# Attention and mixture of experts in one kernel: another order on five engines

## Chip, cores, metric

One core of a Trainium2 chip runs the whole kernel. The metric is the device time of one launch in microseconds (us), median of several runs, against the kernel before on the same chip.

## What is computed

The input x has 8 batches of 512 tokens with 128 channels. The output is x plus an attention without softmax plus a mixture of 12 experts, both of them on the layer-normalised x:

```python
xn = _layernorm(x)
# attention, per batch
q, k, v = (gelu(xn @ W1 + b1) @ W2 + b2 for each of q, k, v)
scores = tril(q @ k.T / sqrt(128 * 256))
a = layernorm(scores @ v) * ln_w + ln_b
# feed-forward
ys = geglu(xn @ Ws1 + bs1) @ Ws2 + bs2              # shared, 128 -> 2*256 -> 128
top_val, top_idx = top_k((xn @ Wr + br) / 1.5, 2)   # 2 of 12 experts per token
w = softmax(top_val)
yr = sum over the 2 of w * (geglu(xn @ We1 + be1) @ We2 + be2)   # 128 -> 2*384 -> 128
out = x + a + ys + yr
```

## The kernel before

The program writes one list of instructions per engine by hand (TensorE or PE, vector or DVE, scalar or ACT, GpSimd or POOL, and the sync engine SP that issues DMAs). Each list runs in the order in which it is written; semaphores (`wait_ge`, `then_inc`) hold an instruction until others are done. No scheduler moves anything, so the place of a call in the list is the order.

It goes through these stages.

1. **Front**, m = 0 to 23: three items (q, k, v) for each of 8 batches, b = m // 3, n = m % 3. `hidden(m)` is the first layer (three matmuls of high and low parts), `gelu(m)` on ACT fills `h_sb`, `second(m)` is the second layer, `evac(m)` on ACT copies q or k out of PSUM, `values(b)` on DVE copies v. `transposes(b)` makes the transposed input, `a_out(b)` on ACT copies it twice (`s_all`, `xT_hi`), `a_low(b)` on DVE or POOL makes the low part `xT_lo`. `a_normal` is split between DVE and ACT. `logits`, `choose`, `ranks`, `place`, `lean_of` and `weights` find for each token the two experts, its slot and its weight, in five groups of batches. POOL then scatters the rows to slots in DRAM, 64 indirect DMAs (`push`).
2. **Shared FFN**, b = 0 to 7: `shared_up` (four groups of three matmuls), `shared_gate` on ACT, `shared_product` on DVE, `shared_down`, `add_shared` on DVE. `assign()` and `assign_rows()` on DVE work out which expert each of the 43 tiles of 256 slots belongs to and where its rows start; SP loads weights and rows by these numbers, and tile 0's rows only when all scatters have landed.
3. **Front attention** of batches 0 to 2: `diag`, `left`, `rest` on PE compute score blocks, `scores_diag` (DVE), `scores_left`, `scores_rest` (ACT) copy them, `attend` multiplies by v, `attention_out` (ACT) copies the result, `attention_stats` (DVE) takes its statistics.
4. **Expert tiles**, j = 0 to 42: `weight_high(j)` on ACT and `weight_low(j)` on DVE split tile j's weights into a high and a low part; `slot_transposes(j)` on PE, `rows_high(j)` on ACT and `rows_low(j)` on DVE do the same for its rows. `expert_up(j, c)`, c = 0 to 2, waits for both low parts (semaphore `e_lo`) and runs six matmuls; `expert_gate` on ACT and `expert_act` on DVE make the product, `expert_down(j - 1, c)` on PE is the second layer of the tile before, `expert_rows` on DVE and `weigh_rows` on ACT finish its rows, and POOL scatters them (`scatter_rows`). The attention of batches 3 to 5 is put between tiles by tables: `DIAG_AT[j]` gives the batch whose `diag` follows tile j, `LEFT_AT`, `REST_AT`, `ATTEND_AT` and `STATS_AT` are one to four tiles later. `MOMENTS_AT` and `SHIFT_AT` give the tile of the normalisation's numbers for a set of three batches, `NORMAL_AT`, `ADD_AT` and `BIAS_AT` those of its use.
5. **Tail**: attention of batches 6 and 7, the last scatters, the sum of all parts, the stores.

Of the kernel before, what the change touches and what calls it, by code (L numbers as in the profile page):

```python
# [21 lines left out]
BATCH, SEQ, D = 8, 512, 128  # L22
# [5 lines left out]
CS, CR = HS // P, HR // P  # L28
# [26 lines left out]
WARM = 80  # L55
LEAN_AT = {5: 1, 11: 2, 16: 3, 21: 4}

# [7 lines left out]
FRONT = 3  # L65
DIAG_AT = {3: 3, 10: 4, 17: 5}
LEFT_AT = {j + 1: b for j, b in DIAG_AT.items()}
REST_AT = {j + 2: b for j, b in DIAG_AT.items()}
ATTEND_AT = {j + 3: b for j, b in DIAG_AT.items()}
STATS_AT = {j + 4: b for j, b in DIAG_AT.items()}  # L70
SETS = ((0, 1, 2), (3, 4, 5), (6, 7))
MOMENTS_AT = {2: 0, 23: 1}
SHIFT_AT = {5: 0, 26: 1}

# [41 lines left out]
def block_kernel(nc, x, first_consts, route_consts, last_consts, bias_cols, bias_rows, w1, w2, ws1, ws2, expert1, expert2,  # L116
# [15 lines left out]
    with ctx:  # L132
# [272 lines left out]
        def _(act):  # L405
# [54 lines left out]
            for m in range(ITEMS):  # L460
                b, n = m // 3, m % 3
                if m + 1 < ITEMS:
                    gelu(m + 1)
                if m == 0:
                    a_normal(2)
                    lean_of(0)
                if n < 2:
                    evac(m)
                if n == 1 and b + 2 < BATCH:
                    a_out(b + 2)  # L470
                if m in LEAN_AT:
                    lean_of(LEAN_AT[m])
                if n == 2 and b + 3 < BATCH:
                    a_normal(b + 3)
                if m == ITEMS - 7:
                    act.wait_ge(shared_in, 32)
                    nc.scalar.activation(ws1_hi[:, :], ws1_sb[:, :], ACT.Copy).then_inc(ws1_high, 1)
# [42 lines left out]
            scores_rest(2, 6)  # L520
            attention_out(2, 7)

# [27 lines left out]
            weight_high(0)  # L550
            rows_high(0)
            for j in range(EXPERT_TILES):
                if j + 1 < EXPERT_TILES:
                    weight_high(j + 1)
                expert_gate(j, 0)
                if j + 1 < EXPERT_TILES:
                    rows_high(j + 1)
                expert_gate(j, 1)
                if j >= 2:
                    weigh_rows(j - 2)  # L560
                expert_gate(j, 2)
                if j in LEFT_AT:
# [19 lines left out]
        def _(dve):  # L582
# [249 lines left out]
            for b in range(BATCH):  # L832
                shared_product(b, 0)
                if b == 0:
                    assign()
                elif b == 1:
                    assign_rows()
                shared_product(b, 1)
                if b:
                    add_shared(b - 1)  # L840
                if b == BATCH - 2:
                    scores_diag(0, 6)
# [29 lines left out]
            weight_low(0)  # L872
            attention_stats(0)
            attention_stats(1)
            attention_stats(2)
            rows_low(0)
# [53 lines left out]
        def _(pe):  # L930
# [85 lines left out]
            for m in range(ITEMS):  # L1016
                b, n = m // 3, m % 3
                if m + 2 < ITEMS:
                    hidden(m + 2)
                if m == 0:  # L1020
                    pe.wait_ge(cast, 1)
                    ranks(0)
                elif m == 10:
                    ranks(2)
                second(m)
                if n == 1 and b + 2 < BATCH:
# [87 lines left out]
            shared_down(BATCH - 1)  # L1114
            attend(2, 7)

# [6 lines left out]
            def expert_up(j, c):  # L1123
                m, u = CR * j + c, j % 2
                if c == 0:
                    pe.wait_ge(e_lo, 2 * j + 2)
                if m == CR:
                    pe.wait_ge(c_out, FRONT)
# [19 lines left out]

            pe.wait_ge(x_add, BATCH)
            pe.wait_ge(c_out, 2)  # L1150
            slot_transposes(0)
            for j in range(EXPERT_TILES):
                for c in range(CR):
# [5 lines left out]
                if j in DIAG_AT:  # L1159
                    pe.wait_ge(c_out, DIAG_AT[j])  # L1160
                    diag(DIAG_AT[j], 3)
                if j in LEFT_AT:
# [77 lines left out]
```

## Time and profile before

| | |
|---|---|
| median of 3 runs | 329.38 us (328.98 to 329.83) |
| profiled execution, its own time | 330.08 us |
| its span in the profile | 328.3 us |
| busy: PE, DVE, ACT, POOL | 305.3, 229.7, 204.8, 168.4 us |

The profiled execution is 0.7 us above the median. A busy time is the sum of an engine's instructions; what an engine waits for stands in the lists of waits, and where in the timeline.

### The profile page before, as it was taken

How to read it: one execution, taken by the hardware profiler on the slowest of the kernel's cores; microseconds unless marked ns; L12 is line 12 of the kernel's file. 1: busy time of each engine (PE TensorE's matmuls, PEld its weight loads, DVE VectorE, ACT ScalarE, POOL GpSimd, SP SyncE). 2: the span in 40 equal slices, each digit the busy share in tenths (PEclk: the TensorE clock that was granted, in tenths of full speed). 3: DMA queues.
4: the chain of work that ended last, by engine and by line, in shares of the span. 5: the costliest groups of instructions: out<-in, count | busy, mean ns of one | idle time of the engine just before them, and what ended most of it. 6: DMA issues, size and time to landing. Idle time of an engine off the chain costs nothing.

```text
span 328.3 us, 7019 instructions
## 1 busy us (share of the span) xinstructions
PE 305.3 (93%) x2255; PEld 275.8 (84%) x2255; DVE 229.7 (70%) x660; ACT 204.8 (62%) x455; POOL 168.4 (51%) x171
## 2 busy tenths in 40 slices
PE   8799999999999949999999999999999999999790
PEld 8667776678899939999898989999998999999640
DVE  5988775686453157865985698869988888775266
ACT  3577677633323236776868687868888888785230
POOL 3567867777776000572444344444864446766220
PEclk9989999999999998999999999999999999999996
DMA  7914543114587300565774576758787777841498
GB/s 210 278 36 145 180 149 123 51 51 136 140 241 300 101 0 0 169 211 189 224 230 159 184 227 225 227 158 272 242 239 228 234 231 247 260 160 44 144 385 262
DMA packets 40532, 59.85 MB, mean 182 GB/s; under 512 B 5360, under 2 KB 24432, under 8 KB 40272
## 3 DMA queue, kind: packets, MB, share of 16 engines
q1 hardware_dynamic: 35696, 49.44, 49.3%
q0 software_dynamic: 4800, 9.97, 8.4%
q8 instruction: 17, 0.28, 0.4%
q14 instruction: 19, 0.16, 0.2%
HBM read 45.24 MB, written 15.17 MB: 184 GB/s over the span
## 4 chain that ended last, share of the span: by engine, by line
PE 68%; DVE 12%; ACT 8%; issue 5%; DMA 3%; POOL 2%; SPq 0%; DVEq 0%; ACTq 0%
PE bank L1143 13%; PE bank L934 10%; PE bank L935 9%; PE bank L936 9%; PE bank L1059 4%; PE bank L1000 4%; PE bank L1085 4%; PE bank L1064 4%; DVE xT_lo L849 3%; ACT qT_all L505 3%; PE bank L1120 2%; PE bank L983 2%; DVE wide L860 2%; PE bank L1192 2%; ACT xT_hi L528 2%
## 5 line engine op out<-in xcount | busy, mean ns | idle before, releaser
L373 POOL DMA_INDIRECT result<-h_sb,wide x86 | 87.5, 1017 | 108.1 <-ACT h_sb L545 93.7
L934 PE MATMUL bank<-xT_hi 128*128 128x256 f32 x258 | 84.2, 326 | 7.1 <-DVE xT_lo L854 6.6
L539 ACT ACTIVATE gate_sb<-bank,down 128x256 f32<-128x256 f32 x129 | 61.0, 473 | 30.4 <-PE bank L936 26.1
L1143 PE MATMUL bank<-down,wide 128*128 128x128 f32 x516 | 78.1, 274 | 0.0
L367 POOL DMA_INDIRECT slot_x<-wide,slot x64 | 62.6, 978 | 23.8 <-issue 18.1
L860 DVE SCALAR_TENSOR_TENSOR wide<-bank,down,gate_sb 128x256 f32<-128x256 f32 x129 | 60.6, 478 | 18.2 <-ACT gate_sb L539 17.1
L936 PE MATMUL bank<-xT_hi,xT_lo 128*128 128x256 f32 x258 | 73.2, 284 | 0.0
L935 PE MATMUL bank<-xT_lo,xT_hi 128*128 128x256 f32 x258 | 73.2, 284 | 0.0
L1143 PEld LDWEIGHTS bank<-down,wide 128*128 128x128 f32 x516 | 68.1, 191 | 0.0
L934 PEld LDWEIGHTS bank<-xT_hi 128*128 128x128 f32 x258 | 49.6, 192 | 9.7 <-DVE xT_lo L854 9.7
L849 DVE TENSOR_TENSOR xT_lo<-up,xT_hi 128x768 fp32r<-128x768 f32 x43 | 41.0, 954 | 22.8 <-ACT xT_hi L528 22.7
L935 PEld LDWEIGHTS bank<-xT_lo,xT_hi 128*128 128x128 f32 x258 | 49.7, 193 | 0.1
L936 PEld LDWEIGHTS bank<-xT_hi,xT_lo 128*128 128x128 f32 x258 | 49.3, 191 | 0.0
L528 ACT ACTIVATE xT_hi<-up 128x768 fp32r<-128x768 f32 x43 | 36.1, 838 | 2.9 <-DMA up<-in_expert 2.9
L545 ACT ACTIVATE h_sb<-h_sb,wide 128x128 f32<-128x128 f32 x86 | 29.5, 393 | 1.1 <-DVE h_sb L868 1.1
L484 ACT ACTIVATE gate_sb<-bank,bcol 128x512 f32<-128x512 f32 x16 | 11.0, 689 | 20.9 <-PE bank L936 19.4
L1064 PE MATMUL bank<-qT_all,kT_all 128*128 128x128 f32 (+2 forms) x112 | 19.8, 320 | 0.0
L1085 PE MATMUL bank<-v_all,s_all 128*128 128x128 f32 x160 | 19.1, 275 | 0.2 <-ACT s_all L495 0.2
L1085 PEld LDWEIGHTS bank<-v_all,s_all 128*128 128x128 f32 x160 | 18.4, 192 | 0.6 <-issue 0.6
L726 DVE SCALAR_TENSOR_TENSOR shared_act<-bank,bcol,gate_sb 128x512 f32<-128x512 f32 x16 | 11.9, 750 | 9.6 <-ACT gate_sb L484 9.4
L868 DVE TENSOR_TENSOR h_sb<-bank,down 128x256 f32<-128x256 f32 x43 | 17.8, 413 | 0.5 <-PE bank L1143 0.5
L854 DVE TENSOR_TENSOR xT_lo<-bank,xT_hi 128x256 fp32r<-128x256 f32 x43 | 17.7, 412 | 0.0
(117 smaller groups left out, 486.7 us busy)
## 6 DMA issues: line engine op xcount, KB each, us to landing
up<-in_expert SPq DMA_DIRECT2D x43, 384.0 KB, 3.3
down<-in_expert SPq DMA_DIRECT2D x43, 259.0 KB, 3.6
wide<-slot_x SPq DMA_DIRECT2D x43, 132.0 KB
wide<-result SPq DMA_DIRECT2D x8, 512.0 KB, 7.7
out<-x_all SPq DMA_DIRECT2D x8, 256.0 KB, 3.4
slot_x<-in_pads SPq DMA_DIRECT2D x12, 132.0 KB
x_all<-in_x SPq DMA_DIRECT2D x3, 512.0 KB, 6.1
wide<-wide SPq DMA_DIRECT2D x3, 512.0 KB, 5.3
```

The source lines that it names most:

```text
L367: nc.gpsimd.indirect_dma_start(slot_x, bass.IndirectOffsetOnAxis(ap=slot[:, k, t:t + 1], axis=0), wide[k][:, t, :], None).then_inc(pushed[ ...
L373: nc.gpsimd.indirect_dma_start(result, bass.IndirectOffsetOnAxis(ap=xs_sb[j % ROW_RING][:, s, D:D + 1].bitcast(u32), axis=0), ys_sb[:, j % ...
L528: nc.scalar.activation(e1_hi[j % 2], e1_sb[k][:, :], ACT.Copy).then_inc(e_whi, 1)
L539: nc.scalar.activation(egate[:, m % 4, :], bank[UP_BANKS[m % 4]][:, 0:SLOTS], ACT.Gelu, bias=e2_sb[j % WEIGHT_RING][:, CR + c:CR + c + 1]) ...
L849: nc.vector.tensor_tensor(e1_lo[j % 2], e1_sb[j % WEIGHT_RING][:, :], e1_hi[j % 2].bitcast(fp32), ALU.subtract).then_inc(e_lo, 1)
L860: nc.vector.scalar_tensor_tensor(eact[:, j % 2, c, :], bank[UP_BANKS[m % 4]][:, SLOTS:2 * SLOTS], e2_sb[j % WEIGHT_RING][:, c:c + 1], egat ...
L934: mm(dst, w_high, x_high, start=True, stop=False)
L935: mm(dst, w_high, x_low, start=False, stop=False)
L936: return mm(dst, w_low, x_high, start=False, stop=True)
L1064: return mm(to, kT_all[:, b * SEQ + j * P:b * SEQ + (j + 1) * P], qT_all[:, b * SEQ + i * P:b * SEQ + (i + n) * P], start=True, stop=True)
L1085: last = mm(bank[at][:, i * D:(i + 1) * D], s_all[:, b % 2, block_at(j, i):block_at(j, i) + P], v_all[:, b * TPB + j, :], start=(j == 0), ...
L1143: last = mm(bank[u][:, s * D:(s + 1) * D], eact[:, u, c, s * P:(s + 1) * P], e2_sb[j % WEIGHT_RING][:, W_DOWN + c * D:W_DOWN + (c + 1) * D ...
```

## The change

The order of the lists changes, and some waits with it; no work is added or removed.

- On PE, `slot_transposes(0)` goes ahead of `attend(2, 7)`, and waits for one shared sum fewer; `ranks(0)` goes behind `second(0)`.
- On ACT, `attention_out(2, 7)` goes behind tile 0's splits; the gelu of the next batch's q goes ahead of `evac` of k; the last `lean_of` is one item later; `weigh_rows` is one gate earlier.
- On DVE, the statistics of batches 0 to 2 go from between the splits of tile 0 into tiles 0 to 2; `assign` and `assign_rows` go behind both products (and `add_shared`) of their batch.
- Batch 3's attention, the first moments and the first shift come one tile later.

```diff
--- before.py
+++ after.py
@@ -53,7 +53,7 @@
 EG = E * GT
 ITEMS = 3 * BATCH
 WARM = 80
-LEAN_AT = {5: 1, 11: 2, 16: 3, 21: 4}
+LEAN_AT = {5: 1, 11: 2, 16: 3, 22: 4}
 
 WEIGHT_RING = 5
 ROW_RING = 8
@@ -63,14 +63,14 @@
 
 
 FRONT = 3
-DIAG_AT = {3: 3, 10: 4, 17: 5}
+DIAG_AT = {4: 3, 10: 4, 17: 5}
 LEFT_AT = {j + 1: b for j, b in DIAG_AT.items()}
 REST_AT = {j + 2: b for j, b in DIAG_AT.items()}
 ATTEND_AT = {j + 3: b for j, b in DIAG_AT.items()}
-STATS_AT = {j + 4: b for j, b in DIAG_AT.items()}
+STATS_AT = {0: 0, 1: 1, 2: 2, **{j + 4: b for j, b in DIAG_AT.items()}}
 SETS = ((0, 1, 2), (3, 4, 5), (6, 7))
-MOMENTS_AT = {2: 0, 23: 1}
-SHIFT_AT = {5: 0, 26: 1}
+MOMENTS_AT = {3: 0, 23: 1}
+SHIFT_AT = {6: 0, 26: 1}
 
 SUMMED = (23, 24, 25, 28, 29, 31, 33, 35)
 
@@ -459,8 +459,10 @@
             gelu(0)
             for m in range(ITEMS):
                 b, n = m // 3, m % 3
-                if m + 1 < ITEMS:
+                if n < 2:
                     gelu(m + 1)
+                if n == 1 and m + 2 < ITEMS:
+                    gelu(m + 2)
                 if m == 0:
                     a_normal(2)
                     lean_of(0)
@@ -518,7 +520,6 @@
             scores_left(2, 7)
             attention_out(1, 5)
             scores_rest(2, 6)
-            attention_out(2, 7)
 
             def weight_high(j):
                 k = j % WEIGHT_RING
@@ -549,15 +550,16 @@
             act.wait_ge(d_a, CS * BATCH)
             weight_high(0)
             rows_high(0)
+            attention_out(2, 7)
             for j in range(EXPERT_TILES):
                 if j + 1 < EXPERT_TILES:
                     weight_high(j + 1)
                 expert_gate(j, 0)
                 if j + 1 < EXPERT_TILES:
                     rows_high(j + 1)
-                expert_gate(j, 1)
                 if j >= 2:
                     weigh_rows(j - 2)
+                expert_gate(j, 1)
                 expert_gate(j, 2)
                 if j in LEFT_AT:
                     scores_left(LEFT_AT[j], 3)
@@ -831,13 +833,13 @@
             dve.wait_ge(a_xn_act, BATCH)
             for b in range(BATCH):
                 shared_product(b, 0)
+                shared_product(b, 1)
+                if b:
+                    add_shared(b - 1)
                 if b == 0:
                     assign()
                 elif b == 1:
                     assign_rows()
-                shared_product(b, 1)
-                if b:
-                    add_shared(b - 1)
                 if b == BATCH - 2:
                     scores_diag(0, 6)
             scores_diag(1, 4)
@@ -870,9 +872,6 @@
                                         ALU.add).then_inc(e_bias, 1)
 
             weight_low(0)
-            attention_stats(0)
-            attention_stats(1)
-            attention_stats(2)
             rows_low(0)
             for j in range(EXPERT_TILES):
                 if j >= 2:
@@ -1017,12 +1016,12 @@
                 b, n = m // 3, m % 3
                 if m + 2 < ITEMS:
                     hidden(m + 2)
+                if m == 10:
+                    ranks(2)
+                second(m)
                 if m == 0:
                     pe.wait_ge(cast, 1)
                     ranks(0)
-                elif m == 10:
-                    ranks(2)
-                second(m)
                 if n == 1 and b + 2 < BATCH:
                     transposes(b + 2)
                 if n == 0 and 1 <= b < BATCH - 1:
@@ -1112,7 +1111,6 @@
             pe.wait_ge(c_mask, 3)
             rest(2, 6)
             shared_down(BATCH - 1)
-            attend(2, 7)
 
             def slot_transposes(j):
                 pe.wait_ge(e_x[j % ROW_RING], 16 * (j // ROW_RING) + 16)
@@ -1124,7 +1122,9 @@
                 m, u = CR * j + c, j % 2
                 if c == 0:
                     pe.wait_ge(e_lo, 2 * j + 2)
-                if m == CR:
+                if m == 0:
+                    pe.wait_ge(c_out, 2)
+                elif m == CR:
                     pe.wait_ge(c_out, FRONT)
                 if m >= 4:
                     pe.wait_ge(e_act, m - 3)
@@ -1146,9 +1146,9 @@
                 if c == CR - 1:
                     last.then_inc(e_y, 1)
 
-            pe.wait_ge(x_add, BATCH)
-            pe.wait_ge(c_out, 2)
+            pe.wait_ge(x_add, BATCH - 1)
             slot_transposes(0)
+            attend(2, 7)
             for j in range(EXPERT_TILES):
                 for c in range(CR):
                     expert_up(j, c)
@@ -1158,6 +1158,7 @@
                         expert_down(j - 1, c)
                 if j in DIAG_AT:
                     pe.wait_ge(c_out, DIAG_AT[j])
+                    pe.wait_ge(x_add, BATCH)
                     diag(DIAG_AT[j], 3)
                 if j in LEFT_AT:
                     pe.wait_ge(c_mask, LEFT_AT[j] + 1)
```

PE between the front attention and the experts, in the kernel before (L1059 is `shared_down(7)`, L1085 `attend(2, 7)`, L1120 `slot_transposes(0)`, L934 to L936 `expert_up`):

```order
L1064 MATMUL bank<-qT_all,kT_all 128x256
L1059 MATMUL bank<-ws_sb,shared_act 128x128 x8
L1085 MATMUL bank<-v_all,s_all 128x128 x10
L1120 MATMUL bank<-cst,wide 128x128 x2
L934 MATMUL bank<-xT_hi 128x256
```

and in the changed kernel, where lines are one or two lower:

```order
L1063 MATMUL bank<-qT_all,kT_all 128x256
L1058 MATMUL bank<-ws_sb,shared_act 128x128 x8
L1118 MATMUL bank<-cst,wide 128x128 x2
L1084 MATMUL bank<-v_all,s_all 128x128 x10
L933 MATMUL bank<-xT_hi 128x256
```

The two transposes of tile 0's rows now stand ahead of the attention's products. DVE at the same place, before (L746 `add_shared(7)`, L849 `weight_low`, L759 `attention_stats`, L854 `rows_low`, L860 `expert_act`):

```order
L746 TENSOR_TENSOR x_all<-x_all,bank 128x512
L849 TENSOR_TENSOR xT_lo<-up,xT_hi 128x768
L759 BN_STATS stats<-qT_all 128x6 x12
L854 TENSOR_TENSOR xT_lo<-bank,xT_hi 128x256
L849 TENSOR_TENSOR xT_lo<-up,xT_hi 128x768
L860 SCALAR_TENSOR_TENSOR wide<-bank,down,gate_sb 128x256
```

and in the changed kernel, two lines higher:

```order
L748 TENSOR_TENSOR x_all<-x_all,bank 128x512
L851 TENSOR_TENSOR xT_lo<-up,xT_hi 128x768
L856 TENSOR_TENSOR xT_lo<-bank,xT_hi 128x256
L851 TENSOR_TENSOR xT_lo<-up,xT_hi 128x768
L862 SCALAR_TENSOR_TENSOR wide<-bank,down,gate_sb 128x256
L856 TENSOR_TENSOR xT_lo<-bank,xT_hi 128x256
L862 SCALAR_TENSOR_TENSOR wide<-bank,down,gate_sb 128x256 x2
L761 BN_STATS stats<-qT_all 128x6 x4
```

The twelve statistics are gone from between the two splits, and the first four of them end tile 0. ACT at the end of tiles 6 and 7, before (L499 `attention_out(3)`, L505 `attention_normal(0)`, L528 `weight_high`, L539 `expert_gate`, L532 `rows_high`, L545 `weigh_rows`):

```order
L499 ACTIVATE qT_all<-bank 128x512
L528 ACTIVATE xT_hi<-up 128x768
L539 ACTIVATE gate_sb<-bank,down 128x256
L532 ACTIVATE xT_hi<-bank 128x256
L539 ACTIVATE gate_sb<-bank,down 128x256
L545 ACTIVATE h_sb<-h_sb,wide 128x128 x2
L539 ACTIVATE gate_sb<-bank,down 128x256
L505 ACTIVATE qT_all<-qT_all,shift,rstd 128x128 x4
L528 ACTIVATE xT_hi<-up 128x768
```

and in the changed kernel at the end of tile 7:

```order
L546 ACTIVATE h_sb<-h_sb,wide 128x128 x2
L540 ACTIVATE gate_sb<-bank,down 128x256 x2
L501 ACTIVATE qT_all<-bank 128x512
L507 ACTIVATE qT_all<-qT_all,shift,rstd 128x128 x4
L529 ACTIVATE xT_hi<-up 128x768
L540 ACTIVATE gate_sb<-bank,down 128x256
L533 ACTIVATE xT_hi<-bank 128x256
```

The copy of batch 3's attention and the normalisation of batch 0 now stand behind each other, ahead of the next split of weights, and the weighing stands ahead of two gates.

## Rows read from the trace of the kernel before

**Rows 1.** The page: PE's busy time; its granted clock in 40 slices, tenths

```profile
PE 305.3 (93%) x2255; PEld 275.8 (84%) x2255; DVE 229.7 (70%) x660; ACT 204.8 (62%) x455; POOL 168.4 (51%) x171
...
PEclk9989999999999998999999999999999999999996
```

**Rows 2.** Waits of TensorE by line and releaser: us in total, times, longest us

```profile
PE bank L934 <- DVE xT_lo L854: 6.6, 5, 4.8
PE bank L983 <- ACT h_sb L432: 1.8, 6, 0.4
...
PE bank L970 <- DVE cum L675: 1.0, 1, 1.0
PE bank L934 <- DVE shared_act L726: 0.7, 1, 0.7
```

**Rows 3.** Windows: length, busy us of five engines, granted clock, DMA share, GB/s

```profile
16.00:20.00 4.00, 4.00 (x9) 1.96 (x9) 3.82 (x19) 2.24 (x5) 1.31 (x2) 0.57 0.01 4
122.00:126.00 4.00, 4.00 (x23) 4.00 (x23) 1.58 (x4) 1.57 (x4) 0.00 (x0) 0.58 0.00 0
```

**Rows 4.** Timeline, first two batches: start us, duration us, engine, line, idle before

```profile
15.79 0.18 PE L970 MATMUL bank<-marks,before 128*128 128x48 f16 x1 [1.01 <-DVE cum L675]
...
17.33 1.11 DVE L619 TENSOR_SCALAR wide<-x_all,mean,rstd 128x128 f32<-128x128 f32 x4
...
19.98 0.60 PE L952 MATMUL bank<-cst,wide 128*128 128x128 f32 x4
```

**Rows 5.** Timeline, shared FFN, DVE: first and last step of assign

```profile
68.14 0.16 DVE L704 TENSOR_TENSOR pad_at<-bank,cst 128x12 int32<-128x12 f32 x1
...
69.90 0.69 DVE L710 TENSOR_REDUCE owner_f<-up 128x43 f32<-128x516 f32 x1
```

**Rows 6.** Timeline from the last front attention to the first expert tiles

```profile
116.25 0.38 PE L1120 MATMUL bank<-cst,wide 128*128 128x128 f32 x2
116.45 0.60 ACT L499 ACTIVATE qT_all<-bank 128x512 f32<-128x512 f32 x1 [3.58 <-PE bank L1085]
116.94 0.83 ACT L528 ACTIVATE xT_hi<-up 128x768 fp32r<-128x768 f32 x1
...
117.81 0.96 DVE L849 TENSOR_TENSOR xT_lo<-up,xT_hi 128x768 fp32r<-128x768 f32 x1 [2.90 <-ACT xT_hi L528]
...
118.68 2.41 DVE L759 BATCH_NORM_STATS2 stats<-qT_all 128x6 f32<-128x128 f32 x12
121.01 0.41 DVE L854 TENSOR_TENSOR xT_lo<-bank,xT_hi 128x256 fp32r<-128x256 f32 x1
...
126.39 0.61 PE L1143 MATMUL bank<-down,wide 128*128 128x128 f32 x4
```

**Rows 7.** The page: the expert stage's product on DVE, 129 times

```profile
L860 DVE SCALAR_TENSOR_TENSOR wide<-bank,down,gate_sb 128x256 f32<-128x256 f32 x129 | 60.6, 478 | 18.2 <-ACT gate_sb L539 17.1
```

**Rows 8.** Timeline: a scatter of group 2; the load of tile 0's rows

```profile
44.14 0.96 POOL L367 DMA_INDIRECT slot_x<-wide,slot  x1 [1.54 <-DVE wide L634]
...
107.39 5.85 SPq L308 DMA_DIRECT2D wide<-slot_x  x6
```

**Rows 9.** Timeline, tiles 6 to 9: attend of batch 3, normalisation of batch 0

```profile
149.82 2.40 PE L1085 MATMUL bank<-v_all,s_all 128*128 128x128 f32 x20
...
152.26 0.60 ACT L499 ACTIVATE qT_all<-bank 128x512 f32<-128x512 f32 x1 [2.20 <-PE bank L1085]
...
155.88 1.64 ACT L505 ACTIVATE qT_all<-qT_all,shift,rstd 128x128 f32<-128x128 f32 x4
...
160.02 0.39 PE L934 MATMUL bank<-xT_hi 128*128 128x256 f32 x1 [0.41 <-DVE xT_lo L854]
```

**Rows 10.** Timeline of the tail: weighing on ACT, scatters on GpSimd

```profile
298.99 0.96 POOL L373 DMA_INDIRECT result<-h_sb,wide  x1 [1.26 <-ACT h_sb L545]
...
300.17 0.69 ACT L545 ACTIVATE h_sb<-h_sb,wide 128x128 f32<-128x128 f32 x2 [0.88 <-DVE h_sb L868]
...
301.51 0.96 POOL L373 DMA_INDIRECT result<-h_sb,wide  x1 [0.30 <-issue]
```

## The prediction

> **What bounds the kernel now.** I read the page's engine shares and clock first, then TensorE's waits, then the timeline around each wait. TensorE (PE) is busy for 93% of the span, and its granted clock is below full in only three of the 40 slices, the third, the sixteenth and the last [rows 1]. So a stage's time is PE's work plus PE's waits plus the slow clock, and only something that ends one of these moves the end. The list of PE's waits names the large ones [rows 2]: one of 4.8 us in the expert stage (with four more of about 0.45 us there, 6.6 us in all), six on the hidden layer's gelu (1.8 us), one of 1.0 us on the first scan and one of 0.7 us in the shared FFN. The two slow stretches are shown by the windows [rows 3]: from 16 to 20 us the mean clock is 0.57, from 122 to 126 us 0.58, full and half speed mixed. At full speed the same work would have taken 4.0 x 0.57 = 2.3 us, so each cost 1.7 us. Each follows a wait: the 1.0 us before 15.79 [rows 4], and the 4.8 us that ended at 121.01 + 0.41 = 121.42 [rows 6]. The 0.7 us wait was followed by none.
>
> **Front stage.** (a) PE's ranks(0) moves behind second(0). Before, PE stood until 15.79 for the first scan [rows 4]; now second(0), whose gelu is long done, fills that gap, and ranks(0) still runs at about 15.8, so vector (DVE) sees its ranks no later. I take the slow stretch to go with the wait: 1.0 + 1.7 us. What is late next: transposes(2). Before they came at 19.98, 4.2 us after ranks(0), of which 1.7 were slow clock: 2.5 us for second(0), hidden(3) and second(1), of which the first now lies ahead, so some 1.6 remain and PE is there at about 17.4. Vector's share of the normalisation starts at 17.33 and its first half takes about 0.55 of the 1.11 [rows 4], so PE waits about 0.6 there. Net 2.1 us. Bounds: 0.4 if the clock falls all the same, 2.7 without the new wait.
> (b) The gelu of the next batch's q goes ahead of the copy of k and of the two copies that follow it on scalar (ACT). Both need second(3b+1), so nothing new is waited for, and the gelu comes sooner by three copies, against waits of at most 0.4 [rows 2]. The copies come later by one gelu; of their readers the logits stand two matmul groups behind, and the low split feeds a hidden layer of the next batch. But vector is nearly full here, 3.82 of 4.00 us [rows 3], and when PE is 3 us ahead, a low split can become late. I take 1.7 of the 1.8 us; bounds 0.8 and 1.8.
> (c) The last lean, one 8-column operation, moves behind the last gelu. Its group of weights is scattered last, so nobody waits for it; I count nothing for it.
> (d) assign() now follows both products of batch 0. It held the second product for 69.90 + 0.69 - 68.14 = 2.45 us [rows 5], and PE waited 0.7 for that [rows 2]. The next product that stands behind it, (1,0), is needed only after shared_down(0), whose 1.8 us cover it; assign_rows likewise stands ahead of batch 2's products, a batch early. Gain 0.7; 0 if one is late. The expert numbers come about 2 us later by this, but PE has gained 3.8 before it.
> Sum of the front: 2.1 + 1.7 + 0.7 = 4.5 us.
>
> **Do tile 0's rows land in time?** PE now transposes them ahead of attend(2,7), so a late landing holds attend too. The sync queue issues their load at 107.39, when the last scatter has landed [rows 8], and I allow 2 us for landing, an estimate (six such loads go out in 5.85 us, one a microsecond). PE's new arrival: before they came at 116.25, right behind attend(2,7) [rows 6], whose 2.2 us now follow: 114.0, less 4.5 is 109.5. The scatters run back to back on GpSimd but for some waits; the longest late one is 1.54 us on the weights of group 2 [rows 8], which come earlier with the front. I expect the load about 1.5 us sooner and landed at 108: covered, by little.
>
> **First expert tile.** Before, ACT was free at 112.87, then waited 3.58 us for attend(2,7), and split tile 0's weights only at 116.94; vector then did 12 statistics, 2.4 us, ahead of the rows' low part [rows 6]. Now the split of weights and rows needs only PE's transposes and falls under attend. So PE starts tile 0 as attend ends: 4.8 us, and the slow stretch after it goes, 1.7 us. What is late next is tile 1. Counting from the end of attend, E: ACT's copy at E + 0.2, split of weights 1 from E + 0.7 to E + 1.5; vector's low part 0.96, product 0.48, rows' low part 0.41 [rows 6, 7], ready at about E + 3.3. PE needs it after tile 0: from 121.42 to 126.39 it did 24 matmuls and four transposes in 4.97 us, less 1.7 for the clock 3.3, so tile 0 (18 matmuls, two transposes) takes 2.4. A new wait of 0.9 us. Net 4.8 + 1.7 - 0.9 = 5.6; bounds 3.9 (the new wait brings a slow stretch) and 6.5 (no wait).
> The statistics lie in tiles 0 to 2 instead, 0.8 us each. Vector's tile is then 0.96 + 0.41 + 3 x 0.48 + 0.4 (the output rows, of the low part's shape) + 0.8 = 4.0 us, but consecutive starts are closer than durations (117.81 to 118.68 is 0.87 for a duration of 0.96), which gives about 3.7, PE's tile (30 matmuls of 0.115 and 0.25). I take no loss; the other bound is 3 x 0.8.
>
> **Batch 3's attention one tile later.** Its attend now ends tile 7, where ACT also normalises batch 0. Before, attend stood in tile 6: PE 149.82 for 2.40 us, ACT waited 2.20 for it and copied; in tile 7 the four normalisations (1.64) began right after the gate, and PE waited 0.41 at 160.02 [rows 9]. Now the order on ACT is gate, wait for attend, copy, normalisations, weights of tile 9. ACT loses 2.2 + 0.5, PE itself 2.2 by attend: the wait grows by 0.5 to 0.6. Batch 3's statistics move to tile 8, beside add_attention(0), and hold tile 10's low parts for another 0.8. Loss 1.4; bounds 0 and 3.0 (2.2 + 0.8). Moments and shift one tile later are still a tile ahead of their reader: nothing.
>
> **The tail.** ACT's weighing of rows goes one gate earlier. GpSimd waited 1.26 us for that of tile 40 and then ran scatters 1.26 us apart [rows 10]; now it catches up until the weighing of tile 41, (300.17 and 0.69), so the third scatter goes at about 301.15 instead of 301.51. 0.4, of which I take half, since the last attention runs beside it: 0.2; bounds 0 and 0.4.
>
> **Sum.** 4.5 + 5.6 - 1.4 + 0.2 = 8.9 us off the profiled 330.08 (its span is 328.3; the 1.8 around it stay): 321.2. That execution lies 0.7 above the median of 329.38, so the prediction is 320.5.
>
> **Rivals.**
> 1. The clock. The rows show no fall after 0.7 us of waiting and one after 1.0 [rows 1, 2]; my new waits of 0.9 in tile 1 and 1.0 to 1.2 in tiles 9 and 10 lie between or above. One more slow stretch, or the first one staying, costs 1.7: 322.2; two, 323.9. The Trainium skill, TensorE: Matmul & The Clock Gate, section "A second HAM failure mode: psum-queue depth-cycling", says that short idle spells between groups of matmuls make the clock swing; by that rule this case would be the likelier one, and the waits of 0.4 to 0.7 us here speak against it. Chance 0.2.
> 2. Vector becomes the bound of the first tiles: three times 0.8 given back, 322.9. For it: 4.0 us by durations against PE's 3.7. Against it: starts closer than durations. Chance 0.12.
> 3. The split does not free the start, since another wait (bank 4's copy, the low part behind the last shared sum on vector) holds PE as long: only 4.5 - 1.4 + 0.2 is left, 326.1. Both are done by 115 on the old clock. Chance 0.04.
> 4. Slower: tile 0's rows land late and hold the transposes, attend and all behind. It eats the whole gain of 8.9 from a landing at 109.5 + 8.9 = 118.4 on, against about 109.4 before; the 64 scatters would each have to come 0.14 us later than the one ahead. A landing at 120 gives 331.0. Nothing in the trace speaks for it. Chance 0.03.
>
> **Numbers.** My own case has 0.57, from 319.0 to 322.0. A better one (no loss in tiles 8 to 10, no new waits) reaches 318.2, chance 0.04. The range 318.2 to 324.0 takes in two slow stretches and rival 2. About 0.3%, 1.0 us, is what a measurement can tell from no change: faster 0.94, same 0.03, slower 0.03.
>
> **What would show it.** Right: PE's list has no wait of 1.0 on the scan, no 0.3 us waits on the gelu and no 4.8 us wait; the windows around 16 and around the first tile show clock 1.00; a wait of about 0.9 at tile 1, and larger ones at tiles 9 and 10. Wrong: a slow stretch where PE was not slow before; waits of PE on the low splits in the front; a wait on slot rows before tile 0; vector never idle in tiles 0 to 3 while PE waits for it.

## The result and the profile after

| | before | changed |
|---|---|---|
| median | 329.29 us (4 runs, 328.98 to 329.83) | 320.31 us (4 runs, 319.98 to 321.64) |
| profiled execution, its own time | 330.08 us | 319.98 us |
| span in the profile | 328.3 us | 318.2 us |

The ratio is 0.9735, 95% interval 0.9712 to 0.9759. The medians differ by 9.0 us, the two profiled executions by 10.1: the one of before lies 0.8 above its median, the one of the changed kernel 0.3 below its own.

The page of the changed kernel, the rows that answer to [rows 1]:

```profile
PE 300.3 (94%) x2255; PEld 272.6 (86%) x2255; DVE 229.0 (72%) x660; ACT 203.4 (64%) x455; POOL 164.2 (52%) x171
...
PEclk9999999999999999999999999999999999999998
```

PE is busy 5.0 us less with the same 2255 matmuls, and only the last slice of its clock is below 9. The waits of TensorE, against [rows 2] (us in total, times, longest):

```profile
PE bank L933 <- DVE xT_lo L856: 4.0, 6, 1.0
...
PE bank L951 <- ACT wide L412: 1.0, 2, 0.7
PE bank L988 <- DVE xT_lo L628: 0.7, 1, 0.7
PE bank L1002 <- ACT h_sb L432: 0.4, 1, 0.4
PE bank L951 <- DVE wide L621: 0.3, 1, 0.3
...
PE bank L969 <- DVE cum L677: 0.2, 1, 0.2
```

The 4.8 us wait, the six gelu waits of the hidden layer and the wait on the shared product are gone, and the one on the scan is 0.2 instead of 1.0. New are 0.3 on the normalised rows and 0.7 on a low split in the front (L988); among the six waits of the expert tiles three are longer than any that tiles 1 to 42 had before, 0.98, 0.84 and 0.78. The windows, against [rows 3] (length, busy us of five engines, granted clock, DMA share, GB/s), show full clock at the three places of interest:

```profile
16.00:20.00 4.00, 3.73 (x22) 2.64 (x21) 3.83 (x20) 4.00 (x10) 1.63 (x2) 1.00 0.06 20
112.00:116.00 4.00, 3.22 (x28) 3.02 (x27) 3.64 (x10) 3.27 (x8) 0.00 (x0) 1.00 0.12 34
116.00:120.00 4.00, 4.00 (x37) 4.00 (x37) 3.41 (x11) 2.64 (x6) 0.00 (x0) 1.00 0.00 0
```

That holds for this execution. The mean granted clock of the four was 0.995 and 0.994 where the time was 319.98 (the profiled one) and 320.06 us, 0.990 where it was 320.56 and 321.64.

The timeline of the front, against [rows 4]: the scan is met with 0.17 of idle time, the transposes of batch 2 come at 17.66 instead of 19.98 and wait 0.27 for vector. Much later the hidden layer of batch 4 waits for its low split:

```profile
15.47 0.18 PE L969 MATMUL bank<-marks,before 128*128 128x48 f16 x1 [0.17 <-DVE cum L677]
...
17.66 0.66 PE L951 MATMUL bank<-cst,wide 128*128 128x128 f32 x4 [0.27 <-DVE wide L621]
...
35.72 0.50 PE L988 MATMUL bank<-xT_lo,w_hi 128*128 128x512 f32 x1 [0.71 <-DVE xT_lo L628]
```

The timeline of the first expert tiles, against [rows 6] and the load of [rows 8]:

```profile
105.92 5.84 SPq L308 DMA_DIRECT2D wide<-slot_x  x6
...
108.34 0.38 PE L1118 MATMUL bank<-cst,wide 128*128 128x128 f32 x2
...
108.56 2.40 PE L1084 MATMUL bank<-v_all,s_all 128*128 128x128 f32 x20
...
110.01 0.42 DVE L856 TENSOR_TENSOR xT_lo<-bank,xT_hi 128x256 fp32r<-128x256 f32 x1
...
110.71 0.36 PE L933 MATMUL bank<-xT_hi 128*128 128x256 f32 x1
...
110.99 0.60 ACT L501 ACTIVATE qT_all<-bank 128x512 f32<-128x512 f32 x1 [1.85 <-PE bank L1084]
...
112.36 0.96 DVE L851 TENSOR_TENSOR xT_lo<-up,xT_hi 128x768 fp32r<-128x768 f32 x1 [1.93 <-ACT xT_hi L529]
...
114.09 0.39 PE L933 MATMUL bank<-xT_hi 128*128 128x256 f32 x1 [0.78 <-DVE xT_lo L856]
...
115.13 0.61 PE L1143 MATMUL bank<-down,wide 128*128 128x128 f32 x4
```

Tile 0's low part ends at 110.43, under the attention's products, and `expert_up(0)` follows them without a wait. Tile 1 waits 0.78 us for its own low part. The first `expert_down` comes at 115.13 instead of 126.39.

The timeline around batch 3's attention, against [rows 9], one tile later than before, with the four normalisations of batch 0 right behind its copy, and two waits instead of one of 0.41:

```profile
144.72 0.60 ACT L501 ACTIVATE qT_all<-bank 128x512 f32<-128x512 f32 x1 [2.21 <-PE bank L1084]
145.22 1.64 ACT L507 ACTIVATE qT_all<-qT_all,shift,rstd 128x128 f32<-128x128 f32 x4
...
149.36 0.39 PE L933 MATMUL bank<-xT_hi 128*128 128x256 f32 x1 [0.98 <-DVE xT_lo L856]
...
154.17 0.39 PE L933 MATMUL bank<-xT_hi 128*128 128x256 f32 x1 [0.84 <-DVE xT_lo L856]
```

The granted clock stays full around both:

```profile
148.00:152.00 4.00, 3.02 (x27) 2.83 (x25) 3.96 (x11) 3.00 (x8) 1.92 (x2) 1.00 0.47 153
152.00:156.00 4.00, 3.16 (x27) 2.97 (x26) 4.00 (x10) 2.90 (x8) 1.92 (x2) 1.00 0.62 197
```

The last scatters, against [rows 10]:

```profile
288.00 0.96 POOL L373 DMA_INDIRECT result<-h_sb,wide  x1 [1.21 <-ACT h_sb L546]
289.26 0.96 POOL L373 DMA_INDIRECT result<-h_sb,wide  x1 [0.30 <-issue]
291.25 0.96 POOL L373 DMA_INDIRECT result<-h_sb,wide  x1 [1.03 <-ACT h_sb L546]
```

Before, the third of these came at 301.51, 10.26 us later, while PE's last tiles come 9.89 us later there than here: 0.37 us more is won on the scatters, and 0.2 of it is left at the end of the span.

### The profile page after: what moved, and what is told of

Its sections match the earlier page's. It is cut to its first block, busy times and chain, and to the rows that moved or that the text cites. A ratio compares the mean times of both kernels' runs of the same rounds, so it can differ in the third digit from the quotient of the medians.

```text
span 318.2 us, 7023 instructions
## 1 busy us (share of the span) xinstructions
PE 300.3 (94%) x2255; PEld 272.6 (86%) x2255; DVE 229.0 (72%) x660; ACT 203.4 (64%) x455; POOL 164.2 (52%) x171
## 4 chain that ended last, share of the span: by engine, by line
PE 67%; DVE 15%; ACT 6%; issue 5%; DMA 3%; POOL 2%; SPq 0%; DVEq 0%
PE bank L1143 13%; PE bank L933 10%; PE bank L934 10%; PE bank L935 10%; PE bank L1058 4%; PE bank L1084 4%; PE bank L1063 4%; DVE xT_lo L851 3%; ACT qT_all L507 3%; PE bank L1118 2%; PE bank L999 2%; DVE wide L862 2%; DMA wide<-result 2%; ACT xT_hi L529 2%; PE bank L1002 1%
## 5 line engine op out<-in xcount | busy, mean ns | idle before, releaser
L373 POOL DMA_INDIRECT result<-h_sb,wide x86 | 83.6, 972 | 104.0 <-ACT h_sb L546 89.9
L540 ACT ACTIVATE gate_sb<-bank,down 128x256 f32<-128x256 f32 x129 | 59.9, 470 | 25.4 <-PE bank L935 24.3
L934 PE MATMUL bank<-xT_lo,xT_hi 128*128 128x256 f32 x258 | 72.7, 282 | 0.0
L934 PEld LDWEIGHTS bank<-xT_lo,xT_hi 128*128 128x128 f32 x258 | 49.2, 191 | 0.1
L935 PEld LDWEIGHTS bank<-xT_hi,xT_lo 128*128 128x128 f32 x258 | 48.6, 189 | 0.0
L432 ACT ACTIVATE h_sb<-bank,bcol 128x512 f32<-128x512 f32 x24 | 16.3, 688 | 9.2 <-PE bank L999 8.9
```

Source lines behind the costliest of these rows:

```text
L373: nc.gpsimd.indirect_dma_start(result, bass.IndirectOffsetOnAxis(ap=xs_sb[j % ROW_RING][:, s, D:D + 1].bitcast(u32), axis=0), ys_sb[:, j % ...
L540: nc.scalar.activation(egate[:, m % 4, :], bank[UP_BANKS[m % 4]][:, 0:SLOTS], ACT.Gelu, bias=e2_sb[j % WEIGHT_RING][:, CR + c:CR + c + 1]) ...
L934: mm(dst, w_high, x_low, start=False, stop=False)
L935: return mm(dst, w_low, x_high, start=False, stop=True)
```

## The experiments

Times are medians; a ratio is to the kernel before on the same chip, with its 95% interval. The comparisons ran on several chips, where the median of the kernel before was between 328.99 and 329.44 us; a difference of two kernels from different comparisons is no better known than that.

**The first tile alone.** The kernel before with the split ahead of the attention's copy, the statistics in tiles 0 to 2, and the first moments and shift a tile later.

```diff
+            rows_high(0)
+            attention_out(2, 7)
...
-            attention_stats(0)
-            attention_stats(1)
-            attention_stats(2)
             rows_low(0)
...
             slot_transposes(0)
+            attend(2, 7)
```

> The kernel before with the first-tile part alone: transposes of tile 0's rows ahead of the last front attend, its copy behind the splits, the statistics in tiles 0 to 2 with the moments and the shift one tile later. My theory: the 4.8 us wait becomes one of 0.8 to 0.9 at tile 1 and the slow stretch after it goes, 5.6 us gained, near 323.7. Rival (vector becomes the bound in tiles 0 to 2): 3 to 4 us, near 325.5.

Measured: 323.43 us against 328.99, ratio 0.9829 (0.98 to 0.9859), 5.6 us less (4.6 to 6.6 by the interval). The term "4.8 + 1.7 - 0.9 = 5.6" stands as forecast, with everything else as before. TensorE's waits on the low parts in its trace have no 4.8 any more, and its clock has no slow slice between the second and the last:

```profile
PE bank L931 <- DVE xT_lo L854: 2.6, 5, 0.8
```

```profile
PEclk9799999999999999999999999999999999999998
```

**The split without the statistics.** The same, but the twelve statistics stay between the two low parts of tile 0.

```diff
+            rows_high(0)
+            attention_out(2, 7)
...
             weight_low(0)
             attention_stats(0)
             attention_stats(1)
             attention_stats(2)
             rows_low(0)
```

> The kernel before with the transposes and both splits of tile 0 ahead of the last front attend, but the statistics of batches 0 to 2 left between the two splits on vector. If the statistics are a part of the 4.8 us wait of their own: the third statistics wait for the last copy, so PE still waits about 2.0 us for tile 0, a little less than 0.8 for tile 1, and the gain is 3 to 4 us, near 325.5. Rival (scalar's place behind attend was the whole wait): 5.6 us, as with the statistics spread.

Measured: 325.11 us against 329.44, ratio 0.9869 (0.981 to 0.9927), 4.3 us less: a little above the 3 to 4 expected, and the interval also holds the 5.6 of the rival. What tells the two apart is the trace. TensorE's longest wait on that low part and the windows behind it:

```profile
PE bank L934 <- DVE xT_lo L854: 3.7, 5, 1.9
```

```profile
116.00:120.00 4.00, 3.03 (x16) 3.04 (x17) 2.59 (x8) 1.30 (x4) 0.00 (x0) 0.70 0.00 0
120.00:124.00 4.00, 4.00 (x33) 4.00 (x32) 2.59 (x6) 2.66 (x6) 0.00 (x0) 0.87 0.00 0
```

The order of the splits takes 2.9 of the 4.8 us; the last 1.9 and the slow clock go only where the statistics are moved too, as in the run above. A wait of 1.9 us here is still followed by half clock.

**The ranks alone.** The kernel before, `ranks(0)` behind `second(0)`.

```diff
-                if m == 0:
-                    pe.wait_ge(cast, 1)
-                    ranks(0)
-                elif m == 10:
+                if m == 10:
                     ranks(2)
                 second(m)
+                if m == 0:
+                    pe.wait_ge(cast, 1)
+                    ranks(0)
```

> The kernel before with ranks(0) behind second(0) alone. My theory: the wait of 1.0 us and the slow stretch of 1.7 us both go, less a new wait for the normalisation: 1.9 to 2.1 us gained, near 327.3, and the granted clock from 16 to 20 us is 1.00. Rival (the clock falls there all the same, since the low activity before it decides): 0.4 us or nothing.

Measured: 328.61 us against 328.99, ratio 0.9984 (0.9962 to 1.0005). That is the lower bound of term (a), 0.4, and not 2.1, which lies outside the interval. Its profiled execution has full clock from 16 to 20 us and a slow stretch ahead of that:

```profile
8.00:12.00 4.00, 2.81 (x24) 2.59 (x25) 3.75 (x17) 2.38 (x6) 2.02 (x2) 0.87 1.13 322
12.00:16.00 4.00, 4.00 (x19) 3.39 (x19) 3.79 (x24) 2.55 (x5) 2.88 (x2) 0.70 1.01 268
```

Over all its 12 executions the mean granted clock is 0.984, over the 23 of the kernel before beside them 0.983. A stretch of 1.7 us less in each would be 0.005 more (1.7 of 327 us).

**The wait filled.** The kernel before with 16 matmuls on zeros ahead of the wait for the scan, which add work and change nothing that is read.

```diff
                 if m == 0:
+                    for _ in range(16):
+                        mm(bank[3][:, 0:P], zeros16[:, :], zeros16[:, :], start=True, stop=True)
                     pe.wait_ge(cast, 1)
```

> The kernel before with 16 matmuls of zeros (128x128, fp16, results unused) put into TensorE's 1.0 us wait ahead of ranks(0); the order is unchanged and the wait's length too. If the slow stretch goes with the idle wait: clock 1.00 from 16 to 20 us and 1.7 us gained, near 327.6. If something else brings it: no change.

Measured: 329.48 us, ratio 1.0025 (1.0001 to 1.005). The windows of its profiled execution:

```profile
16.00:20.00 4.00, 4.00 (x21) 2.73 (x20) 3.83 (x19) 3.53 (x8) 1.24 (x2) 1.00 0.02 3
116.00:120.00 4.00, 0.10 (x1) 0.10 (x1) 3.76 (x15) 1.21 (x3) 0.00 (x0) 0.76 0.00 0
120.00:124.00 4.00, 4.00 (x19) 4.00 (x20) 1.73 (x4) 1.22 (x3) 0.00 (x0) 0.50 0.00 0
```

In this execution the clock stays full from 16 to 20, and yet the median of the 12 is no better, nor is their mean clock (0.983, as before). That contradicts the theory that filling the wait is worth 1.7 us.

**The assignment alone.** The kernel before, `assign` and `assign_rows` behind both products.

```diff
-                if b == 0:
-                    assign()
-                elif b == 1:
-                    assign_rows()
                 shared_product(b, 1)
                 if b:
                     add_shared(b - 1)
+                if b == 0:
+                    assign()
+                elif b == 1:
+                    assign_rows()
```

> The kernel before, with one part alone: in the first two batches of the shared expert the slot assignment (VectorE) stands behind both shared products instead of between them. My theory (term d): the wait of TensorE for the product of the first batch and what follows from it goes, 0.7 us forecast and 0.9 to 1.05 us read off the changed kernel's trace, so 0.7 to 1.1 us faster than before and a ratio near 0.997. Rival: the assignment ends later and so the slots, the scatters and the first tile's rows come later; the first tile then waits for rows and the time is the same or up to 1 us longer.

Measured: 328.12 us against 329.0, ratio 0.998 (0.9956 to 1.0004), 0.9 us less by the medians, an interval that just reaches no change. The wait on the product is not in its list. This run also says something of the clock, since it has the front of before up to there. Its wait on the scan, on the timeline, and the window after it:

```profile
15.97 0.18 PE L970 MATMUL bank<-marks,before 128*128 128x48 f16 x1 [1.04 <-DVE cum L675]
```

```profile
16.00:20.00 4.00, 4.00 (x20) 2.73 (x21) 3.79 (x20) 3.43 (x8) 1.16 (x1) 1.00 0.00 0
```

The same wait of 1.0 us as in [rows 4], and no slow stretch behind it.

**The gelus alone.** The kernel before, the gelu of the next batch's q ahead of the copies.

```diff
-                if m + 1 < ITEMS:
+                if n < 2:
                     gelu(m + 1)
+                if n == 1 and m + 2 < ITEMS:
+                    gelu(m + 2)
```

> The kernel before with the new order of the gelus alone. My theory: the six waits of 0.3 to 0.4 on the gelu go, each worth 0.3 by the list of waits; in the trace of the change each was worth 0.5. So 1.8 to 3.2 us gained, less a late low split of batch 4 that PE, less far ahead here, should not meet. Near 326.5. Rival (later copies of k and of the input take back what the gelu gives): within 0.5 us of before.

Measured: 326.85 us against 329.44, ratio 0.9917 (0.9894 to 0.9941), 2.6 us less. That is more than the 1.8 us that all six waits add up to. The timeline shows why. In the kernel before, two groups of TensorE around one of the waits:

```profile
27.88 1.05 PE L1003 MATMUL bank<-w_sb,h_sb 128*128 128x128 f32 x8
29.09 0.50 PE L983 MATMUL bank<-xT_hi,w_hi 128*128 128x512 f32 x1 [0.17 <-ACT h_sb L432]
```

and in this kernel, where nothing is waited for:

```profile
27.00 1.05 PE L1005 MATMUL bank<-w_sb,h_sb 128*128 128x128 f32 x8
27.81 0.48 PE L985 MATMUL bank<-xT_hi,w_hi 128*128 128x512 f32 x1
```

Both first groups last 1.05 us, but without the wait the second starts 0.81 us after the first, 0.24 before its end. The wait shows as 0.17 and costs 29.09 - 27.88 - 0.81 = 0.40 us. By the starts of the groups further behind, the six waits were worth 0.44 to 0.67 each, 3.4 us together. Of that this kernel's profiled execution keeps 3.2 at the end of the front.

**Batch 3's attention back at tile 3.** The changed kernel with the old table.

```diff
-DIAG_AT = {4: 3, 10: 4, 17: 5}
+DIAG_AT = {3: 3, 10: 4, 17: 5}
```

> The changed kernel with batch 3's attention back at tiles 3 to 7 (statistics at 7). My theory: the waits of 0.98 and 0.84 at tiles 9 and 10 become one of 0.4, 1.3 to 1.4 us faster than the changed kernel, near 319.0, if the earlier attention costs nothing in tiles 3 to 6. Rival (vector is so full in tiles 2 to 4 that the block has to come later): equal to the changed kernel or slower.

Measured: 319.41 us, ratio 0.9707 (0.9677 to 0.9737). The waits of 0.98 and 0.84 are one of 0.41 again, and its trace wins 1.34 us between tiles 8 and 11. The later place is a loss, of the size forecast (1.4), by the traces; the median is 0.9 below the changed kernel's, with intervals that overlap.

**The normalisation of batch 0 a tile later instead.** The changed kernel, so that copy and normalisations fall into different tiles.

```diff
-NORMAL_AT = {7: 0,
+NORMAL_AT = {8: 0,
...
-ADD_AT = {8: 0,
+ADD_AT = {9: 0,
...
-BIAS_AT = {9: 0,
+BIAS_AT = {10: 0,
```

> The changed kernel with batch 0's normalisation, its addition and its bias one tile later (8, 9 and 10), so that the normalisation no longer stands behind attend of batch 3 in the same tile. My theory: the waits of 0.98 and 0.84 become one of about 0.4; 1.3 to 1.4 us from tile 8 to tile 12 against the changed kernel. Rival (the late copy of attend alone delays the weights of tile 9): the 0.98 stays.

Measured: 318.81 us, ratio 0.9675 (0.9622 to 0.9728), 1.5 below the changed kernel's median, with intervals that overlap. One wait of 0.40 is left at tile 10, and the trace wins 1.69 us between tiles 9 and 11. What made the loss is that steps came to share a tile, not the later attention in itself. Two pairs did, the copy and the normalisation in tile 7, the statistics and the addition in tile 8; this run parts both at once and does not say how much each cost. Its profiled execution (320.94, the longest of its four) shows the clock at another place:

```profile
36.00:40.00 4.00, 3.60 (x11) 2.15 (x12) 3.25 (x11) 1.12 (x2) 3.50 (x3) 0.66 1.27 425
```

**The low split of batch 4 sooner.** The changed kernel, to take away the new wait in the front.

```diff
-            a_stats(4)
             choose(2)
             a_low(4)
             values(2)
+            a_stats(4)
             place(2)
```

> The changed kernel with the last group's layer statistics on vector moved behind the low split and the values of batch 4 (and behind the third choice). If vector's load is what makes that low split late: the 0.71 us wait at 35.72 goes and the front is 1.2 us shorter there. Rival: the later statistics delay GpSimd's root and with it its scatters, so tile 0's rows land late and the 1.2 us come back as a wait ahead of tile 0.

Measured: 322.04 us, ratio 0.9791 (0.9742 to 0.9839), 1.7 us more than the changed kernel by the medians, with intervals that overlap a little. The wait of 0.71 is gone and PE reaches tile 0's rows at 107.51 instead of 108.34, but TensorE's waits have a new one, and the timeline shows it with the load that it is for:

```profile
PE bank L1118 <- DMA wide<-slot_x: 2.7, 1, 2.7
```

```profile
107.94 2.55 SPq L308 DMA_DIRECT2D wide<-slot_x  x3
...
110.19 0.41 PE L1118 MATMUL bank<-cst,wide 128*128 128x128 f32 x2 [2.68 <-DMA wide<-slot_x]
```

The load goes out at 107.94, 2.0 us later than in the changed kernel, and PE came sooner. Of the 2.0, 1.4 are GpSimd's last scatter (104.22 against 102.78): as the rival has it, GpSimd now waits for the later statistics before it takes their root, ahead of its scatters.

```profile
36.60 1.67 POOL L351 TENSOR_TENSOR rstd<-var_eps,half_neg 128x8 f32<-128x8 f32 x1 [1.07 <-DVE var_eps L602]
```

Rows are there 2.25 us after the issue. If they took as long in the changed kernel, they landed at about 108.2 there, an estimate, against PE's arrival at 108.34: covered by 0.2 us.

**The weighing alone.** The kernel before, `weigh_rows` one gate earlier.

```diff
-                expert_gate(j, 1)
                 if j >= 2:
                     weigh_rows(j - 2)
+                expert_gate(j, 1)
                 expert_gate(j, 2)
```

> The kernel before, with one part alone: ScalarE weighs the rows of tile j-2 ahead of the second gate of tile j instead of behind it. My theory (term of the tail): 0.2 us forecast, 0.45 us read off the changed kernel's trace between the last tiles and the end, so 0 to 0.5 us faster (ratio 0.9985 to 1.000) and nothing moved before the last ten tiles; the waits of TensorE for banks are the same or fewer. Rival: ScalarE's weighing now delays gates on which TensorE waits, tile by tile, and the kernel is 0.5 to 2 us slower.

Measured: 328.03 us against 329.0, ratio 0.9975 (0.9954 to 0.9997), 1.0 us less by the medians. In its trace the tiles from 1 on stand within 0.14 us of before and the span is 0.4 shorter, as the theory has it. The median says more than twice this. A part of that may be the clock: six of the 12 executions have a mean clock of 0.986 or more, six of the 23 of the kernel before beside them. The rest stays open.

**Tile 1's weights split in scalar's idle time.** The changed kernel; ACT waited 1.85 us for attend there.

```diff
             rows_high(0)
+            weight_high(1)
             attention_out(2, 7)
             for j in range(EXPERT_TILES):
-                if j + 1 < EXPERT_TILES:
+                if 0 < j < EXPERT_TILES - 1:
                     weight_high(j + 1)
```

> The changed kernel, with one step moved on ScalarE: the high part of the second tile's weights is split ahead of the copy of batch 2's attention output instead of behind it, in the 1.9 us in which ScalarE waits there for TensorE. My theory: the wait of TensorE at the second tile (0.78 us, for the low part of that tile's rows, which VectorE makes behind the low part of the weights) is the price of the copy's place and goes; the second tile's down product comes 0.7 to 0.8 us sooner after the first tile's, and the whole is 0.5 to 0.8 us faster than the changed kernel (some 319.6 us). Rival: the wait is given back at a later tile, because the copy or the gate behind it is late next, and the time is that of the changed kernel within 0.3 us.

Measured: 319.09 us, ratio 0.9708 (0.9679 to 0.9736), 1.2 below the changed kernel's median, with intervals that overlap. The wait of 0.78 at tile 1 is gone, tile 2 comes 0.94 us sooner, counted from tile 1, and all of it is kept to the end. The same as above: 0.78 of idle time cost more than 0.78.

**Both together.** That step and the later normalisation.

> The changed kernel with that step moved on ScalarE, and with the three normalization steps of batch 0 one tile later each (which alone gave 318.8 us). If the two waits they take away (0.78 at the second tile, 1.4 of the 1.8 around tiles 9 and 10) add up, some 2.2 us less than the changed kernel: 318.0 us, with 317.5 to 318.8 as its bounds; it is then faster than both kernels. Rival: one of the two hides the other or brings a new wait, and it is no faster than 318.8 us.

Measured: 317.55 us, ratio 0.9674 (0.9639 to 0.9708), 2.8 us below the changed kernel's median; the two intervals just do not meet (0.9708 against 0.9712). Its waits on the low parts, and vector's split of weights 1, which now lies under attend:

```profile
PE bank L934 <- DVE xT_lo L857: 1.8, 4, 0.5
```

```profile
110.43 0.95 DVE L852 TENSOR_TENSOR xT_lo<-up,xT_hi 128x768 fp32r<-128x768 f32 x1
```

Against the trace of the changed kernel it wins 0.95 us at tile 2 and 1.7 us between tiles 9 and 11, which is the sum of the two. It is the fastest kernel here.

## Why the prediction was right, and where not

The time was right: 320.5 forecast, 320.31 measured. By its terms, read off the starts of the same groups in the two profiled executions (the 0.33 ahead of any edit is a difference of these executions, and no gain of the change):

| step | forecast | measured |
|---|---|---|
| ahead of any edit | 0 | 0.33 |
| (a) ranks | 2.1 | 1.94 |
| (b) gelus | 1.7 | 3.4 - 1.2 = 2.2 |
| (c) lean, and the way to the shared FFN | 0 | 0.14 |
| (d) assignment | 0.7 | 1.07 |
| first tile | 5.6 | 5.58 |
| batch 3's attention | -1.4 | -1.37 |
| tail | 0.2 | 0.2 |
| sum | 8.9 | 10.1 |

**(a) is the step that failed.** "I take the slow stretch to go with the wait: 1.0 + 1.7 us" fits the profiled pair, which shows 1.94, and it is not what the edit gives. Alone it gives 0.4, the bound that the prediction named "if the clock falls all the same". Some executions have a slow stretch in the front and others don't, and it has no fixed place. Of the 14 profiled executions of this study seven had one before 44 us: three from 16 to 20, three between 8 and 16, one from 36 to 44. Of the five whose list has the full 1.0 us wait on the scan, the stretch follows it in three (before, the gelus alone, the weighing alone) and not in two (the split without statistics, the assignment alone). None of the nine others has it there, so the wait may have a part in where the stretch lies; that the loss goes with the wait is what the medians and the mean clocks of the two runs above (ranks alone, wait filled) do not bear out, though they can't exclude a small share. What brings the stretch stays open.

The kernel with the assignment alone, which has the same order up to there and no stretch in its trace, came from the scan to the next transposes 1.65 us faster than before. Of the 1.94 us that leaves 0.3 for the edit, near the 0.4 of its medians; the rest was the luck of the executions that were profiled, one with the stretch and one without.

The forecast of the median still held, because other terms were too small by about as much: by the parts run alone, 0.4 + 2.6 + 0.9 + 5.6 less 0.9 to 1.4 for batch 3's attention and with 0.2 to 1.0 of the tail make 8.3 to 9.6, and 9.0 were measured. That misses of both signs met is luck too. The sum is rough: each part is known to 0.7 to 1.0 us, and none of them has the late low split of (b), which the whole has.

**(b) and (d) were mis-sized by one mistake.** The prediction priced a wait by the idle time of its row. A PE group's row ends later than the next group can start, so a wait costs here about 0.24 us more than it shows: 3.4 us instead of 1.8 for the six gelus, and for the product some 0.9 instead of 0.7 (1.07 by the table; the rest is not assigned). The caveat in (b), "a low split can become late", came true at 35.72 and took 1.2 of it back by the starts behind it, and such a wait is also one of the prediction's signs of being wrong. The bounds of (b), 0.8 and 1.8, hold neither the 2.2 of the pair nor the 2.6 of the gelus alone.

**The first tile** went as worked out: the start freed, no slow clock, and what was late next was tile 1, with 0.78 against 0.9. Taken alone it gave 5.6 in the medians too. Here the slow stretch does belong to the wait: all seven profiled executions whose kernel keeps a wait of 1.9 us or more at `expert_up(0)` have half clock between 112 and 128 us, and none of the seven without it has. Two of the 14, the first tile with and without the statistics moved, differ in nothing but the place of the statistics and of the moments and the shift that follow from them.

**Tile 0's rows.** "Covered, by little" was 0.2 us by the estimate above, and the kernel that used it up waited 2.7.

**Batch 3's attention** cost what was forecast, by the waits named (0.98 and 0.84), and the runs show that the shared tiles were the cause.

**The rivals.** Of the first, one half came about in some executions: "the first one staying". Two of the changed kernel's four have a mean clock of 0.990 instead of some 0.995, and two traces with the same front have a stretch there (batch 3's attention back, the later normalisation). The other half, a fall behind the new waits, did not: the clock from 112 to 120 was 1.00 with 0.78 of waiting in it, and it was 1.00 from 148 to 156 with 0.98 and 0.84. The Trainium skill (TensorE: Matmul & The Clock Gate, "A second HAM failure mode: psum-queue depth-cycling") reports of another kernel that short idle spells between groups of matmuls made the clock swing; in the expert tiles here that did not show at waits up to 0.98 us. The other three did not come about. On the second, tiles 2 to 5 of the changed kernel start 3.70 us apart, as tiles 2 to 4 did before, so four statistics a tile cost vector nothing that PE waits for.

## What to carry to other kernels

Price a wait by the distance between the starts of the two groups around it, against the same pair where nothing is waited for; here an idle time of 0.17 us cost 0.40, and one of 0.78 cost 0.94. Before a slow clock goes into a sum, look for it in a second execution: here only the stretch that was there in every profiled execution with the wait, and in none without it, went with the edit. When a wait is taken away, look for idle time of the engine ahead of it in which a step of the next tile can run, and for a tile in which steps of one engine come together: these two moves gave another 2.8 us.

## What was not expected of the hardware

- The slow stretch of the front lay at 16 to 20 us in one trace and not at all in another that runs the same instructions up to there; when it fell at 8 to 16, ahead of the scan, the wait there took up a part of its loss. Over all comparisons the kernel before took between 327.79 and 331.25 us, and its mean granted clock goes with that: of 59 executions, 17 with 0.985 or more have a median of 328.3 us, 32 from 0.980 to 0.985 one of 329.1, 10 below 0.980 one of 330.3.
- At `slot_transposes(0)` a wait of 2.68 us (the run with the low split sooner) was followed by full clock, and at `expert_up(0)` one of 1.9 us by half clock. What tells the two apart was not tried and stays open.
